# The type table of a graph kernel, built in pairs of receiver blocks

## The chip, the cores and the metric

The kernel runs on one core of a Trainium2 chip. The metric is the device time in microseconds (us). Three runs of the kernel before took 17738.79, 17741.72 and 17743.86 us, so the median is 17741.72 us.

## The reference, cut to what matters

The reference runs four graph layers over 12500 nodes of 64 features and 400000 edges, with a layer normalisation after each. The third layer gives every edge one of 16 weight matrices by its type and sums the products at the edge's receiver:

```
h_src = feat[src]
for r in range(16):
    mask = etypes == r
    msg = msg + h_src * mask[:, None] @ weight[r]      # weight[r] is 64 x 64
out = segment_sum(msg, dst)
```

The kernel turns this round. It first multiplies every node by all 16 matrices and keeps the results as a table in DRAM (the type table). Each edge then gathers the one row of 64 values that belongs to its source and its type. Only the making of that table is touched here.

## The kernel before, in words

Nodes lie in 98 receiver blocks (`WINS`) of 128 nodes (`P`), so `m.x` is 128 partitions x 98 blocks x 64 features (`D`). The program is a row of stages, each with a barrier behind it. The function `middle` (L1394) is the stage between the second layer's edge pass and the third layer's. It does two things at the same time, on seven groups (`BLOCKS`) of 14 receiver blocks (`BK`).

The first is the node work. POOL gathers the attention sums of a group with 14 indirect DMAs (L1452). DVE then runs a chain of 37 operations on the group (L1500 to L1533), each waiting for the one before. At four places (`HANDS`) the chain hands over to ACT: two exponentials (L1542, L1543, hand 0), one exponential (L1545, hand 1), and two square roots (L1547, hands 2 and 3). The exponentials and the roots need different tables of ACT, and a table load stands ahead of hands 0 and 2.

The second is the type table. For each receiver block j, PE turns the 128 x 64 block into 64 x 128 by a transpose (L1581, tile `mi_pt`). ACT copies it to SBUF (L1553, `mi_xT`). PE multiplies it by the 16 matrices laid side by side, as two products of 512 columns (L1591) into the two halves of a PSUM buffer of 1024 columns (`mi_po`, two buffers). ACT copies both halves to SBUF (L1560, `mi_tab`, three buffers). SP stores 128 x 1024 values, 512 KB, to the table (L1439). Each type-table product contracts over 64 rows. Values are f32, and each f32 product shows in the trace as two weight loads (PEld) and two matmul records.

The order is written out by hand on each engine's queue. PE works on the products of block j and then on the transpose of block j+2. The transpose of a group's first block waits until the group's 37 node operations are done (L1578). ACT works on the copy of transpose j+1, then on the two copies of block j, and behind the blocks with j % 14 in 1, 3, 6, 9 on one of the four hands of the next group (L1571, L1572). There it waits for DVE if DVE is not there yet, and everything behind it on ACT's queue waits too. SP waits for the copies of block j and issues its store. Before the stage's loop can begin, group 0 goes through its node work with nothing beside it.

Of the kernel before, what the change touches and what calls it, by code (L numbers as in the profile page):

```python
# [8 lines left out]
F32 = mybir.dt.float32  # L9
# [4 lines left out]
P = 128  # L14
NODES, EDGES, D = 12500, 400000, 64
ETYPES, EDIM, HEADS, HF = 16, 16, 4, 16
HEADS3 = 2
TILES = EDGES // P
WINS = -(-NODES // P)
# [1374 lines left out]
def middle(nc, m, ln_scale, ln_bias, weight):  # L1394
# [4 lines left out]
    BK = 14  # L1399
    BLOCKS = WINS // BK  # L1400
    assert BLOCKS * BK == WINS
    W2 = ETYPES * D
    with ExitStack() as ctx:
        def sb(n, shape, dt=F32):
            return ctx.enter_context(nc.sbuf_tensor(f"mi_{n}", shape, dt))
# [3 lines left out]
        own, low, none, top, fac, den = [sb(n, [P, BK, HEADS]) for n in ("own", "low", "none", "top", "fac", "den")]  # L1409
        mean, var, rstd = [sb(n, [P, BK]) for n in ("mean", "var", "rstd")]  # L1410
        gain, bias = sb("gain", [P, D]), sb("bias", [P, D])
        w_sb, xT, tab = sb("w", [D, ETYPES, D]), sb("xT", [D, 2, P]), sb("tab", [P, 3, W2])
        pt = ctx.enter_context(nc.psum_tensor("mi_pt", [P, 2, 512], F32))
        po = ctx.enter_context(nc.psum_tensor("mi_po", [P, 2, W2], F32))
        s_moves, s_at, s_vecs, s_nodes, s_act, s_turned, s_xT, s_mm, s_tab = [m.sem(f"mi_{n}") for n in (
            "moves_in", "at_chain", "vectors_in", "node_chain", "act", "turned", "xT", "product", "tab")]
        s_in = [m.sem(f"mi_in{b}") for b in range(BLOCKS)]
# [1 line left out]
        s_out = [m.sem(f"mi_out{r}") for r in range(3)]  # L1419
        N_AT, PER = 8, 37  # L1420
# [3 lines left out]
        @block.sync  # L1424
        def _(sp):
            sp.wait_ge(s_at, 1)
            sp.dma_start(last[:, 0:WINS - 1], m.move_d.unsqueeze(0).broadcast_to([P, WINS - 1])).then_inc(s_moves, 16)
            t1 = m.t1_d.rearrange("(j p) w -> p j w", p=P)
            for b in range(BLOCKS):
                js = slice(b * BK, (b + 1) * BK)  # L1430
                sp.dma_start(wn[:, js, :], t1[:, js, 0:D]).then_inc(s_in[b], 16)
                sp.dma_start(m.x[:, js, :], m.x_d[:, js, :]).then_inc(s_in[b], 16)
                if b == 0:
                    sp.dma_start(gain[:], ln_scale.unsqueeze(0).broadcast_to([P, D])).then_inc(s_vecs, 16)
                    sp.dma_start(bias[:], ln_bias.unsqueeze(0).broadcast_to([P, D])).then_inc(s_vecs, 16)
                    sp.dma_start(w_sb[:], weight.rearrange("r i o -> i r o")).then_inc(s_vecs, 16)
            for j in range(WINS):
                sp.wait_ge(s_tab, j + 1)
                sp.dma_start(m.t2_d[j], tab[:, j % 3, :]).then_inc(s_out[j % 3], 16)  # L1439
            for r in range(3):  # L1440
                sp.wait_ge(s_out[r], 16 * len(range(r, WINS, 3)))

        @block.gpsimd
        def _(pool):
# [11 lines left out]
        def _(dve):  # L1456
# [35 lines left out]
            for b in range(BLOCKS):  # L1492
                js = slice(b * BK, (b + 1) * BK)
                y, x = wn[:, js, :], m.x[:, js, :]
                acc = got[:, b % 2]
                acc4 = acc[:, :, 0:HEADS * HC].rearrange("p j (h c) -> p j h c", h=HEADS)
                summed = acc4[:, :, :, HF:HC].rearrange("p j h o -> p j (h o)")
                link.turn(0, b, PER)
                hands.clear()
                link(dve.tensor_tensor(own[:], m.ssr[:, js, 0:HEADS], m.ssr[:, js, HEADS:], ALU.add))  # L1500
                link(dve.scalar_tensor_tensor(out=own[:], in0=own[:], scalar=0.01, in1=own[:], op0=ALU.mult, op1=ALU.max))
                dve.wait_ge(s_got[b % 2], 16 * BK * (b // 2 + 1))
                link(dve.tensor_scalar(none[:], summed, 0.0, -BIG, ALU.is_le, ALU.mult))
                link(dve.tensor_tensor(low[:], acc[:, :, HEADS * HC:ATT], none[:], ALU.add))
                link(dve.tensor_tensor(top[:], low[:], own[:], ALU.max))
                link(dve.tensor_tensor(fac[:], low[:], top[:], ALU.subtract))
                link(dve.tensor_tensor(own[:], own[:], top[:], ALU.subtract))
                hand(b)
                link(dve.tensor_tensor(den[:], summed, fac[:], ALU.mult))
                link(dve.tensor_tensor(den[:], den[:], own[:], ALU.add))  # L1510
                link(dve.reciprocal(den[:], den[:]))
                link(dve.tensor_tensor(fac[:], fac[:], den[:], ALU.mult))
                link(dve.tensor_tensor(own[:], own[:], den[:], ALU.mult))
                link(dve.tensor_tensor(heads(sq[:]), acc4[:, :, :, 0:HF], bc(fac[:], 3, HF), ALU.mult))
                dve.wait_ge(s_in[b], 32)
                link(dve.tensor_tensor(heads(y), heads(y), bc(own[:], 3, HF), ALU.mult))
                link(dve.tensor_tensor(y, y, sq[:], ALU.add))
                link(dve.tensor_scalar(sq[:], y, 0.0, None, ALU.min))
                hand(b)
                link(dve.tensor_scalar(y, y, 0.0, -1.0, ALU.max, ALU.add))  # L1520
                link(dve.tensor_tensor(y, y, sq[:], ALU.add))
                spread(y, b)
                link(dve.tensor_scalar(var[:], var[:], 1.0 / D, LN1_EPS, ALU.mult, ALU.add))
                hand(b)
                scale(y)
                dve.wait_ge(s_vecs, 48)
                link(dve.tensor_tensor(y, y, bc(gain[:], 1, BK), ALU.mult))
                link(dve.tensor_tensor(y, y, bc(bias[:], 1, BK), ALU.add))
                link(dve.tensor_tensor(x, x, y, ALU.add))
                spread(x, b)  # L1530
                link(dve.tensor_scalar(var[:], var[:], 1.0 / D, LN_EPS, ALU.mult, ALU.add))
                hand(b)
                scale(x)  # L1533
                assert link.n == PER and tuple(hands) == HANDS, (link.n, hands)

        @block.scalar
        def _(act):
            def help_nodes(b, h):

                act.wait_ge(s_nodes, b * PER + HANDS[h])  # L1540
                if h == 0:
                    act.activation(fac[:], fac[:], ACT.Exp)  # L1542
                    act.activation(own[:], own[:], ACT.Exp).then_inc(s_act, 1)  # L1543
                elif h == 1:
                    act.activation(sq[:], sq[:], ACT.Exp).then_inc(s_act, 1)  # L1545
                else:
                    act.activation(rstd[:], var[:], ACT.Sqrt).then_inc(s_act, 1)  # L1547

            def turn_out(j):
                act.wait_ge(s_turned, j + 1)  # L1550
                if j >= 2:
                    act.wait_ge(s_mm, j - 1)
                act.copy(xT[:, j % 2, :], pt[0:D, j % 2, 0:P]).then_inc(s_xT, 1)  # L1553

            def take(j):
                act.wait_ge(s_mm, j + 1)
                if j >= 3:
                    act.wait_ge(s_out[j % 3], 16 * (j // 3))
                for k in range(2):
                    ins = act.copy(tab[:, j % 3, k * 512:(k + 1) * 512], po[:, j % 2, k * 512:(k + 1) * 512])  # L1560
                ins.then_inc(s_tab, 1)

            for h in range(4):
                help_nodes(0, h)
            turn_out(0)
            for j in range(WINS):
                if j + 1 < WINS:
                    turn_out(j + 1)
                take(j)
                b, k = j // BK + 1, j % BK  # L1570
                if b < BLOCKS and k in (1, 3, 6, 9):  # L1571
                    help_nodes(b, (1, 3, 6, 9).index(k))  # L1572

        @block.tensor
        def _(pe):
            def turn(j):
                if j % BK == 0:
                    pe.wait_ge(s_nodes, (j // BK + 1) * PER)  # L1578
                if j >= 2:
                    pe.wait_ge(s_xT, j - 1)  # L1580
                pe.transpose(pt[0:D, j % 2, 0:P], m.x[:, j, :], m.ident[:]).then_inc(s_turned, 1)  # L1581

            turn(0)
            turn(1)
            pe.wait_ge(s_vecs, 48)
            for j in range(WINS):
                pe.wait_ge(s_xT, j + 1)
                if j >= 2:
                    pe.wait_ge(s_tab, j - 1)
                for k in range(2):  # L1590
                    ins = pe.matmul(po[:, j % 2, k * 512:(k + 1) * 512], xT[:, j % 2, :],  # L1591
                                    w_sb[:].rearrange("i r o -> i (r o)")[:, k * 512:(k + 1) * 512], start=True, stop=True)
                ins.then_inc(s_mm, 1)
                if j + 2 < WINS:
                    turn(j + 2)


def keep_nodes(nc, m):
# [395 lines left out]
```

## Time and profile before

| what | value |
|---|---|
| median of three runs | 17741.72 us |
| the profiled execution's span | 17739.7 us |
| busy share PE, PEld, DVE, ACT, POOL | 47%, 41%, 52%, 26%, 71% |
| HBM read and written | 719.41 MB, 202.59 MB |
| stores of the type table | 98 of 512.0 KB, median 2.6 us to landing |
| chain that ended last | DVE, ACT and issue, each about 0% of the span |

The profiled execution's own time is known by its span, 17739.7 us, which is 2.0 us below the median and inside the spread of the three runs with the few microseconds around a span. The shares are averages over the whole program and its stages have different limits, so they say little about one stage. The chain that ended last reaches back only through the last stage. The stage in question is some 450 us of the 17740, and it has to be read by its own stretch, about 8713 to 9170 us after the start.

### The profile page before, as it was taken

The numbers are of one execution on the slowest core, as the hardware profiler recorded it, in microseconds if no ns is written. First come the engines' busy times: TensorE is split into PE (matmuls) and PEld (weight loads), VectorE is DVE, ScalarE is ACT, GpSimd is POOL, SyncE is SP. The second block draws the span as 40 slices with busy tenths as digits, with TensorE's granted clock in tenths as the row PEclk, the third lists the DMA queues.
The fourth block names the chain that finished last, engine by engine and source line by source line (L and its number), as shares of the span: only waits on it lengthen the run. The fifth ranks groups of instructions, "written<-read, shape, count | busy, mean of one in ns | idle before, by whom it ended". The sixth has DMA issues, their size and how long they took to land. (4 is left out here: it accounts for less than half of the span.)

```text
span 17739.7 us, 243798 instructions
## 1 busy us (share of the span) xinstructions
PE 8262.1 (47%) x37230; PEld 7307.6 (41%) x37231; DVE 9192.3 (52%) x26728; ACT 4616.2 (26%) x18625; POOL 12572.1 (71%) x13216
## 2 busy tenths in 40 slices
PE   3444433333555555555573333333333444444443
PEld 3444433333455555555433333333332444444443
DVE  4333333333477777777647777633334444444444
ACT  1222222221122222222222111100002444444443
POOL 7777777773477777777537777777773777777775
PEclk9999999999999999999999999999998555555555
DMA  2111111111333333333331111211112222222222
GB/s 59 42 42 42 40 27 26 26 26 21 87 85 85 85 85 85 85 85 85 99 113 27 26 26 30 44 26 26 26 26 39 53 54 53 53 53 54 53 53 46
DMA packets 718643, 930.85 MB, mean 52 GB/s; under 512 B 303438, under 2 KB 329164, under 8 KB 716422
## 3 DMA queue, kind: packets, MB, share of 16 engines
q0 software_dynamic: 423856, 454.56, 14.8%
q1 hardware_dynamic: 294618, 474.69, 8.8%
q14 instruction: 142, 1.16, 0.0%
q8 instruction: 27, 0.44, 0.0%
HBM read 719.41 MB, written 202.59 MB: 52 GB/s over the span
## 5 line engine op out<-in xcount | busy, mean ns | idle before, releaser
L838 POOL DMA_INDIRECT l_rows<-t_d,l_idx_st x3232 | 3108.6, 962 | 1182.5 <-issue 970.0
L1173 POOL DMA_INDIRECT gat_rows<-t_d,gat_idx_st x3232 | 3064.4, 948 | 1006.3 <-issue 965.2
L614 POOL DMA_INDIRECT l_rows<-in_x,l_idx_st x3232 | 3062.7, 948 | 994.6 <-issue 972.1
L1768 POOL DMA_INDIRECT p_rows<-x_d,p_idx_st x3232 | 3061.4, 947 | 993.2 <-issue 965.5
L850 PE MATMUL l_ps<-l_rows,l_oh 128*128 128x64 f32 x6464 | 1483.1, 424 | 2647.6 <-DMA l_rows<-t_d,l_idx_st 1309.3
L626 PE MATMUL l_ps<-l_msg,l_oh 128*128 128x65 f32 x6464 | 1482.2, 421 | 2311.7 <-DVE acc L341 1675.0
L850 PEld LDWEIGHTS l_ps<-l_rows,l_oh 128*128 128x128 f32 x6464 | 1409.2, 331 | 2723.0 <-issue 2574.0
L626 PEld LDWEIGHTS l_ps<-l_msg,l_oh 128*128 128x128 f32 x6464 | 1409.1, 331 | 2394.7 <-DVE acc L341 2181.6
L341 DVE TENSOR_TENSOR acc<-acc,l_ps 128x65 f32 x3232 | 725.2, 224 | 2602.5 <-DVE acc L341 1790.7
L1277 PE MATMUL gat_ps<-gat_msg,gat_oh 128*128 128x72 f32 x6464 | 1488.6, 425 | 1059.4 <-DVE gat_msg L1337 1059.4
L1277 PEld LDWEIGHTS gat_ps<-gat_msg,gat_oh 128*128 128x128 f32 x6464 | 1409.2, 331 | 1176.1 <-DVE gat_tot L1357 1143.0
L1869 DVE TENSOR_TENSOR acc<-acc,p_ps 128x130 f32 x3232 | 940.5, 291 | 1699.8 <-issue 1293.1
L866 DVE TENSOR_TENSOR acc<-acc,l_ps 128x64 f32 x3232 | 713.7, 221 | 1735.8 <-PE l_ps L850 1008.8
L585 ACT ACTIVATE l_msg<-l_rows,l_w_st 128x64 f32<-128x64 f32 x3232 | 814.9, 335 | 3064.4 <-DMA l_rows<-in_x,l_idx_st 3064.4
L1790 ACT ACTIVATE p_msg<-p_rows,p_msg 128x64 f32<-128x64 f32 x6464 | 1586.6, 333 | 13.1
L1823 PE MATMUL p_ps<-p_msg,p_oh 128*128 128x130 f32 x6464 | 1518.9, 428 | 31.9 <-DVE acc L1869 9.4
L1823 PEld LDWEIGHTS p_ps<-p_msg,p_oh 128*128 128x128 f32 x6464 | 1412.4, 330 | 56.3 <-issue 32.7
L309 DVE TENSOR_SCALAR l_oh<-row,l_key_st 128x128 f32<-128x128 f32 x6464 | 1398.4, 307 | 60.6 <-issue 48.4
L1813 PE MATMUL p_pr<-srb,p_ohT 128*128 x3232 | 437.1, 186 | 2079.7 <-DVE p_sc L1858 2060.4
L1813 PEld LDWEIGHTS p_pr<-srb,p_ohT 128*128 128x128 bf16 x3232 | 337.4, 104 | 2255.2 <-issue 2188.4
L1786 ACT ACTIVATE p_msg<-p_sc 128x16 f32<-128x16 f32 x404 | 87.9, 218 | 2289.6 <-DVE p_sc L1858 2289.6
L1357 DVE TENSOR_TENSOR_SCAN gat_tot<-gat_decay,gat_inc 128x612 f32<-128x612 f32 x404 | 578.3, 1432 | 13.9
(304 smaller groups left out, 11705.9 us busy)
## 6 DMA issues: line engine op xcount, KB each, us to landing
cur_d<-gat_cur SPq DMA_DIRECT2D x404, 288.0 KB
gat_keyrow<-keyb_d SPq DMA_DIRECT2D x404, 256.0 KB
p_keyrow<-keyb_d SPq DMA_DIRECT2D x404, 256.0 KB, 3.4
l_rows<-in_x,l_idx_st POOLq DMA_INDIRECT x3232, 2.4
gat_rows<-t_d,gat_idx_st POOLq DMA_INDIRECT x3232
l_rows<-t_d,l_idx_st POOLq DMA_INDIRECT x3232, 2.4
p_rows<-x_d,p_idx_st POOLq DMA_INDIRECT x3232
t_d<-mi_tab SPq DMA_DIRECT2D x98, 512.0 KB, 2.6
```

The source lines that it names most:

```text
L309: ins = dve.tensor_scalar(oh[:, s, :], m.row[:], keys[:, s:s + 1], None, ALU.is_equal)
L585: ins = act.activation(msg[:, r % 2, s, 0:D], rows[:, r, s, :], ACT.Copy, scale=w_st[:, r, s:s + 1])
L614: pool.indirect_dma_start(rows[:, r, s, :], None, table, bass.IndirectOffsetOnAxis(idx_st[:, r, s:s + 1], 0)).then_inc(s_rows[r], 16)
L626: ins = pe.matmul(ps[:, r % 2, s, 0:WD], oh[:, r % 2, s, :], msg[:, r % 2, s, :], start=True, stop=True)
L838: pool.indirect_dma_start(rows[:, r, s, :], None, table, bass.IndirectOffsetOnAxis(idx_st[:, r, s:s + 1], 0)).then_inc(s_rows[r], 16)
L850: ins = pe.matmul(ps[:, r % 2, s, 0:D], oh[:, r % 2, s, :], rows[:, r, s, :], start=True, stop=True)
L1173: pool.indirect_dma_start(rows[:, r, s, :], None, m.t1_d, bass.IndirectOffsetOnAxis(idx_st[:, r, s:s + 1], 0)).then_inc(s_rows[r], 16)
L1277: ins = pe.matmul(ps[:, s, 0:ATT], oh[:, r, s, :], msg[:, r % 2, s, :], start=True, stop=True)
L1768: pool.indirect_dma_start(rows[:, r, s, :], None, m.x3_d, bass.IndirectOffsetOnAxis(idx_st[:, r, s:s + 1], 0)).then_inc(s_rows[r], 16)
L1790: ins = act.activation(msg[:, r % 2, s, h * D:(h + 1) * D], rows[:, r, s, 0:D], ACT.Copy, scale=msg[:, r % 2, s, HEADS3 * D + h:HEADS3 * D ...
L1823: ins = pe.matmul(total(r, s), oh[:, r, s, :], msg[:, r % 2, s, :], start=True, stop=True)
L1869: dve.tensor_tensor(there, there, total(r, s), ALU.add).then_inc(s_acc, 1)
```

## The change

Two receiver blocks are taken together as a pair, 49 pairs in all (7 a group). One transpose turns 128 x 128 values, so the features of the even block end on partitions 0 to 63 and those of the odd block on partitions 64 to 127. The weights are loaded twice, once on each half of the partitions. Each half k of the 1024 columns is computed for both blocks: one product uses rows 0 to 63 of PE's array and the other rows 64 to 127, each into a PSUM bank of its own. There are three such two-bank buffers. ACT copies 1024 columns at a time, one copy for each k. SP stores two blocks at once (1 MB). ACT's hands stand behind the pairs with q % 7 in 0, 1, 3, 4.

```diff
-        w_sb, xT, tab = sb("w", [D, ETYPES, D]), sb("xT", [D, 2, P]), sb("tab", [P, 3, W2])
+        w_sb, xT, tab = sb("w", [2 * D, ETYPES, D]), sb("xT", [2 * D, 2, P]), sb("tab", [P, 3, 2, W2])
-        po = ctx.enter_context(nc.psum_tensor("mi_po", [P, 2, W2], F32))
+        po = ctx.enter_context(nc.psum_tensor("mi_po", [P, 3, 2, 512], F32))
@@ sync
-                    sp.dma_start(w_sb[:], weight.rearrange("r i o -> i r o")).then_inc(s_vecs, 16)
-            for j in range(WINS):
-                sp.wait_ge(s_tab, j + 1)
-                sp.dma_start(m.t2_d[j], tab[:, j % 3, :]).then_inc(s_out[j % 3], 16)
+                    for h in range(2):
+                        sp.dma_start(w_sb[h * D:(h + 1) * D], weight.rearrange("r i o -> i r o")).then_inc(s_vecs, 16)
+            for q in range(PAIRS):
+                sp.wait_ge(s_tab, 2 * q + 2)
+                sp.dma_start(m.t2_d[2 * q:2 * q + 2].rearrange("j p w -> p j w"), tab[:, q % 3]).then_inc(s_out[q % 3], 16)
@@ scalar
-            def take(j):
-                act.wait_ge(s_mm, j + 1)
-                if j >= 3:
-                    act.wait_ge(s_out[j % 3], 16 * (j // 3))
-                for k in range(2):
-                    ins = act.copy(tab[:, j % 3, k * 512:(k + 1) * 512], po[:, j % 2, k * 512:(k + 1) * 512])
-                ins.then_inc(s_tab, 1)
+            def turn_out(q):
+                act.wait_ge(s_turned, q + 1)
+                if q >= 2:
+                    act.wait_ge(s_mm, 2 * (q - 1))
+                act.copy(xT[:, q % 2, :], pt[:, q % 2, 0:P]).then_inc(s_xT, 1)
+            def take(q, k):
+                u = 2 * q + k
+                act.wait_ge(s_mm, u + 1)
+                if k == 0 and q >= 3:
+                    act.wait_ge(s_out[q % 3], 16 * (q // 3))
+                act.copy(tab[:, q % 3, :, k * 512:(k + 1) * 512], po[:, u % 3]).then_inc(s_tab, 1)
@@
-                if b < BLOCKS and k in (1, 3, 6, 9):
-                    help_nodes(b, (1, 3, 6, 9).index(k))
+                if b < BLOCKS and k in (0, 1, 3, 4):
+                    help_nodes(b, (0, 1, 3, 4).index(k))
@@ tensor
-                pe.transpose(pt[0:D, j % 2, 0:P], m.x[:, j, :], m.ident[:]).then_inc(s_turned, 1)
+                pe.transpose(pt[:, q % 2, 0:P], m.x[:, 2 * q:2 * q + 2, :].rearrange("p j d -> p (j d)"), m.ident[:]).then_inc(s_turned, 1)
-                for k in range(2):
-                    ins = pe.matmul(po[:, j % 2, k * 512:(k + 1) * 512], xT[:, j % 2, :],
-                                    w_sb[:].rearrange("i r o -> i (r o)")[:, k * 512:(k + 1) * 512], start=True, stop=True)
-                ins.then_inc(s_mm, 1)
+                for k in range(2):
+                    u = 2 * q + k
+                    if u >= 3:
+                        pe.wait_ge(s_tab, u - 2)
+                    for h in range(2):
+                        rows = slice(h * D, (h + 1) * D)
+                        ins = pe.matmul(po[:, u % 3, h, :], xT[rows, q % 2, :],
+                                        w_sb[rows].rearrange("i r o -> i (r o)")[:, k * 512:(k + 1) * 512], start=True, stop=True)
+                    ins.then_inc(s_mm, 1)
```

## Rows read from the trace of the kernel before

**Rows 1.** Windows view: busy time by engine, clock, DMA; the table's loop.

```profile
8768.00:9168.00 400.00, 397.52 (x490) 126.94 (x490) 143.60 (x222) 144.64 (x336) 67.38 (x70) 1.00 0.35 134
```

**Rows 2.** Timeline, one receiver block: start, length, engine, line, what.

```profile
9101.36 0.42 PE L1581 MATMUL mi_pt<-ident,x 128*64 128x128 f32 x1
...
9101.71 3.78 PE L1591 MATMUL mi_po<-mi_w,mi_xT 64*128 64x512 f32 x4
...
9102.73 0.34 PEld L1591 LDWEIGHTS mi_po<-mi_w,mi_xT 64*128 64x128 f32 x1 [0.52 <-issue]
9103.58 0.34 PEld L1591 LDWEIGHTS mi_po<-mi_w,mi_xT 64*128 64x128 f32 x1 [0.52 <-issue]
...
9105.42 0.42 PE L1581 MATMUL mi_pt<-ident,x 128*64 128x128 f32 x1
9105.53 1.07 ACT L1560 COPY mi_tab<-mi_po 128x512 f32<-128x512 f32 x2 [2.84 <-PE mi_po L1591]
```

**Rows 3.** Timeline, first transposes, last copies, first instruction of the next stage.

```profile
8767.96 0.64 PE L1581 MATMUL mi_pt<-ident,x 128*64 128x128 f32 x2 [67.52 <-DVE x L1490]
...
9165.78 1.07 ACT L1560 COPY mi_tab<-mi_po 128x512 f32<-128x512 f32 x2 [2.34 <-PE mi_po L1591]
9169.95 0.32 SPq L769 DMA_DIRECT2D l_idx<-rel_d  x1
```

**Rows 4.** Waits of the loop: total us, times, longest.

```profile
ACT mi_tab L1560 <- PE mi_po L1591: 253.4, 98, 3.7
...
DVE mi_den L1509 <- ACT mi_own L1543: 123.9, 6, 22.8
DVE mi_rstd L1489 <- ACT mi_rstd L1547: 43.6, 12, 6.4
```

**Rows 5.** Groups by form: busy us, mean ns of one.

```profile
L1560 ACT COPY mi_tab<-mi_po 128x512 f32<-128x512 f32 x196 | 105.2, 588 | 253.4 <-PE mi_po L1591 253.4
L449 ACT COPY n_catT<-n_pt 128x896 f32<-128x896 f32 x14 | 12.7, 905 | 157.3 <-PE n_pt L438 157.3
L438 PEld LDWEIGHTS n_pt<-ident,n_cat 128*128 128x128 f32 x98 | 18.9, 222 | 61.7 <-DVE n_cat L418 61.7
L1581 PEld LDWEIGHTS mi_pt<-ident,x 128*64 128x64 f32 x98 | 12.4, 127 | 212.0 <-issue 144.3 <-DVE x L1490 67.7
```

**Rows 6.** Timeline, ACT's hands and the DVE chain of one group.

```profile
9005.12 1.28 ACT L1542 ACT_TABLE_LOAD   x1
...
9006.91 0.25 DVE L1509 TENSOR_TENSOR mi_den<-mi_got,mi_fac 128x56 f32<-128x56 f32 x1 [22.81 <-ACT mi_own L1543]
...
9011.86 0.63 DVE L1518 TENSOR_SCALAR mi_sq<-mi_wn 128x896 f32<-128x896 f32 x1
...
9013.10 0.96 ACT L1545 ACTIVATE mi_sq<-mi_sq 128x896 f32<-128x896 f32 x1
...
9020.67 0.18 DVE L1523 TENSOR_SCALAR mi_var<-mi_var 128x14 f32<-128x14 f32 x1
...
9027.03 0.24 DVE L1489 RECIPROCAL mi_rstd<-mi_rstd 128x14 f32<-128x14 f32 x1 [6.19 <-ACT mi_rstd L1547]
...
9036.51 0.17 DVE L1531 TENSOR_SCALAR mi_var<-mi_var 128x14 f32<-128x14 f32 x1
...
9038.07 1.09 DVE L1490 TENSOR_TENSOR x<-x,mi_rstd 128x896 f32<-128x896 f32 x1
```

**Rows 7.** DMA view: rate in 0.2 us slices over two stores; the issue's landing.

```profile
GB/s 0 82 389 430 389 451 369 451 62 0 0 0 0 0 0 0 0 0 0 0 0 0 328 471 389 410 369 471 185 0 0 0 0 0 0 0 0 0 0 41
...
t_d<-mi_tab SPq DMA_DIRECT2D x98, 512.0 KB, 2.6
```

**Rows 8.** Windows ahead of the loop and in the last pass; a PE wait there.

```profile
8700.00:8768.00 68.00, 0.48 (x4) 0.28 (x4) 28.81 (x52) 5.33 (x12) 27.33 (x28) 1.00 0.53 120
...
13700.00:13800.00 100.00, 48.68 (x240) 43.62 (x240) 43.41 (x129) 43.30 (x190) 75.62 (x81) 0.58 0.25 53
...
14504.65 1.09 PE L1813 MATMUL p_pr<-srb,p_ohT 128*128 x8 [3.81 <-DVE p_sc L1858]
```

More of the change, by code:

```diff
@@ L1401, in middle @@
     assert BLOCKS * BK == WINS
-    W2 = ETYPES * D
+    W2, PAIRS, BKP = ETYPES * D, WINS // 2, BK // 2
+    assert 2 * BKP == BK and W2 == 2 * 512
     with ExitStack() as ctx:
@@ L1435, in _ @@
                     sp.dma_start(bias[:], ln_bias.unsqueeze(0).broadcast_to([P, D])).then_inc(s_vecs, 16)
-                    sp.dma_start(w_sb[:], weight.rearrange("r i o -> i r o")).then_inc(s_vecs, 16)
-            for j in range(WINS):
-                sp.wait_ge(s_tab, j + 1)
-                sp.dma_start(m.t2_d[j], tab[:, j % 3, :]).then_inc(s_out[j % 3], 16)
+                    for h in range(2):
[3 more added lines that the diff above has]
+                sp.dma_start(m.t2_d[2 * q:2 * q + 2].rearrange("j p w -> p j w"), tab[:, q % 3]).then_inc(s_out[q % 3], 16)
             for r in range(3):
-                sp.wait_ge(s_out[r], 16 * len(range(r, WINS, 3)))
+                sp.wait_ge(s_out[r], 16 * len(range(r, PAIRS, 3)))
         @block.gpsimd
@@ L1525, in _ @@
                 scale(y)
-                dve.wait_ge(s_vecs, 48)
+                dve.wait_ge(s_vecs, 64)
                 link(dve.tensor_tensor(y, y, bc(gain[:], 1, BK), ALU.mult))
@@ L1547, in help_nodes @@
                     act.activation(rstd[:], var[:], ACT.Sqrt).then_inc(s_act, 1)
[L1549 to L1553, printed above, removed]
-            def take(j):
-                act.wait_ge(s_mm, j + 1)
-                if j >= 3:
-                    act.wait_ge(s_out[j % 3], 16 * (j // 3))
-                for k in range(2):
-                    ins = act.copy(tab[:, j % 3, k * 512:(k + 1) * 512], po[:, j % 2, k * 512:(k + 1) * 512])
-                ins.then_inc(s_tab, 1)
+            def turn_out(q):
[9 more added lines that the diff above has]
+                act.copy(tab[:, q % 3, :, k * 512:(k + 1) * 512], po[:, u % 3]).then_inc(s_tab, 1)
             for h in range(4):
@@ L1565, in _ @@
             turn_out(0)
[L1566 to L1570, printed above, removed]
-                if b < BLOCKS and k in (1, 3, 6, 9):
-                    help_nodes(b, (1, 3, 6, 9).index(k))
+            for q in range(PAIRS):
+                if q + 1 < PAIRS:
+                    turn_out(q + 1)
+                take(q, 0)
+                take(q, 1)
+                b, k = q // BKP + 1, q % BKP
+                if b < BLOCKS and k in (0, 1, 3, 4):
+                    help_nodes(b, (0, 1, 3, 4).index(k))
@@ L1574, in _, with turn @@
         @block.tensor
         def _(pe):
[L1576 to L1580, printed above, removed]
-                pe.transpose(pt[0:D, j % 2, 0:P], m.x[:, j, :], m.ident[:]).then_inc(s_turned, 1)
+            def turn(q):
+                if q % BKP == 0:
+                    pe.wait_ge(s_nodes, (q // BKP + 1) * PER)
+                if q >= 2:
+                    pe.wait_ge(s_xT, q - 1)
+                pe.transpose(pt[:, q % 2, 0:P], m.x[:, 2 * q:2 * q + 2, :].rearrange("p j d -> p (j d)"), m.ident[:]).then_inc(s_turned, 1)
@@ L1583, in _ @@
             turn(0)
             turn(1)
[L1585 to L1589, printed above, removed]
-                for k in range(2):
-                    ins = pe.matmul(po[:, j % 2, k * 512:(k + 1) * 512], xT[:, j % 2, :],
-                                    w_sb[:].rearrange("i r o -> i (r o)")[:, k * 512:(k + 1) * 512], start=True, stop=True)
-                ins.then_inc(s_mm, 1)
-                if j + 2 < WINS:
-                    turn(j + 2)
+            pe.wait_ge(s_vecs, 64)
@@ new lines, in _ @@
+            for q in range(PAIRS):
+                pe.wait_ge(s_xT, q + 1)
+                for k in range(2):
+                    u = 2 * q + k
[6 more added lines that the diff above has]
+                    ins.then_inc(s_mm, 1)
+                if q + 2 < PAIRS:
+                    turn(q + 2)
```

## The prediction, made before the changed kernel ran

> **What bounds the kernel now.** The page's busy shares average over all stages, so I read the stage's own stretch. The windows view comes first [rows 1]: in 400 us of the table's loop PE is busy 397.52 us, ACT 144.64, DVE 143.60, POOL 67.38, DMA a third. The reader is to see one full engine there. The timeline of one block comes next [rows 2]: PE's transpose starts at 9101.36 and again at 9105.42, 4.06 us later, and 98 x 4.06 = 397.9 us is the loop. It runs from 8767.96 to the last copy's end at 9165.78 + 1.07 = 9166.85, 398.9 us [rows 3]. The waits view comes last [rows 4]: ACT waited 253.4 us for PE's products, and DVE waited 123.9 and 43.6 us for hands that stand behind those copies on ACT's queue. So PE paces everything, and the node work has slack that only PE's slowness gives it.
>
> **One block on PE, taken apart** [rows 2]. A product record starts each 9103.58 - 9102.73 = 0.85 us; I call this a pass, T. Four passes are 3.41 us. The first weight load shows for 9102.73 - 9101.71 - 0.85 = 0.17 us. The transpose holds PE 9101.71 - 9101.36 = 0.35 us. The rest of 4.06, 0.13 us, is the drain between products and transpose. Extras besides passes are 0.65 us a block.
>
> **Transposes in pairs.** 98 become 49. One now loads 128 columns instead of 64: 0.222 against 0.127 us [rows 5], so extras are 0.65 + 0.10 = 0.75 us a pair, where two blocks paid 1.30. That alone is 49 x 0.55 = 27 us of PE.
>
> **Products on two halves of the rows.** The number of passes stays: eight a pair. The trace has no two products on different row halves, so the cost lies between two ends. If they don't overlap at all, a pair is 8T + 0.75 = 7.58 us. If each half works for itself and starts stay in program order, the order (half 0 pass a, b, half 1 pass a, b) lets half 1's first pass go with half 0's second, and half 1's second with the next product's first: two passes each T, one T to fill, 5T = 4.27, a pair of 5.0 us. Nothing of the rows is shared: operands lie on other partitions, results in other banks, and the eight loads, 0.34 us each if one at a time [rows 2], are 2.7 us and fit beside 4.27. I take the lower end, 5.0. Between them lies the case in which a load for the other half starts only when the pass ahead has started: about a third of a microsecond before three of the changes of half, a pair of 6.0. Below 5.0, if the transpose need not drain and the fill vanishes, 4T + 0.65 = 4.06.
>
> The Trainium skill ("TensorE: Matmul & The Clock Gate", Part 3: Packing small matmuls) says that matmuls in different row groups run side by side, starting in order a few ns apart. No row here shows it; by that rule the pair is the 5.0 above.
>
> **Copies by ACT.** Each pair has two copies of 1024 columns and one of 128. From 512 columns in 588 ns and 896 in 905 ns [rows 5], 1024 take about 1.0 us; two and the 0.25 of the transpose's copy are 2.3 us of 5.0. They are beside PE. The skill ("TensorEngine Tiling (Array Packing)", PSUM Bottleneck) warns that emptying PSUM may bound after such a speedup; the trace's 2.3 of 5.0 speaks against it here, unless a pair fell under 2.3 us.
>
> **Stores.** A store of 512 KB moves at 370 to 470 GB/s for some 1.3 us and lands in 2.6 us [rows 7]; 1 MB should land in about 3.9 us, and three buffers give it about 10. Hidden, except the last: +1.3 us at the end. The second load of the weights is issued in SP's first series, while group 0's node work runs (the 67.52 us wait of [rows 3]): 0; uncovered it would be under one store's 2.6 us. SP's issues fall from 98 to 49, and SP only waits: 0.
>
> **The node work becomes late.** With PE at 5.0, seven pairs take 35 us where 14 blocks took 57. Now the DVE chain and ACT's place matter [rows 6]. From hand 0's exponentials (9006.40, after the table load) DVE starts at 9006.91 and ends its part at 9012.49; hand 1 takes 0.96; then DVE runs to 9020.85; after hand 2 from 9027.03 to 9036.68; after hand 3, 0.27 + 1.09 (9037.80 to 9039.16). Hand 2 and what follows, to the end of the group: 0.3 + 9.65 + 0.3 + 1.36 = 11.7 us. Hand 3 stands behind pair 4, one pair after hand 2, so ACT will stand there for about 10 us where a pair lasts 5: DVE is the limit, PE runs out of copied transposes and idles about 4 us. And PE's transpose of the next group's first pair stands behind pair 5's products and ahead of pair 6's, and waits for that end. From the end of a group's nodes to the next: PE does the pairs 6, 0, 1, 2, 3 (5 x 5.0; hands 0 and 1 are ready in time, 6.1 us apart), then 0.25 us to ACT [the copy starts at 9105.53, the last pass ends by 9105.28, rows 2], the copy 1.0, the root's table load 1.28, and the 11.7: 25 + 14.3 = 39.3 us. POOL's 14 gathers (14 x 1.25 us pitch) have two groups' time: hidden.
>
> **Sum.** With a pair of P: the first group's nodes end at 0.8 + 4P + 14.2 = 35.0; five times 39.3 = 196.5; then eight pairs (the last of group 5 and seven) and the last copy, 8P + 1 = 41. Together 272.5 us against 398.9: -126.4, and +1.3 for the last store, -125. From the span 17739.7 that is 17614.7; the median stands 2.0 above it, so **17617 us, 0.70% faster**. In general the loop is 37P + 87.5, unless P is over 7.1, where PE bounds it again with 49P.
>
> **Rivals.**
> *Loads don't run ahead (P = 6.0).* 37 x 6.0 + 87.5 = 309.5: -89 + 1.3 = -88, 17654. For: in [rows 2] the next load starts exactly when the pass ahead of it starts. Against: there both use the same rows and must wait for the spare weights to be taken.
> *The change doesn't do what it says (P = 7.58).* The passes go one after another. 49 x 7.58 = 371.4, +1.3 for the store: -26, 17716. For: no overlap of two products is in the trace, and f32 products come as two passes that may bind the array. Against: nothing shared.
> *The clock falls, slower.* PE, full until now, idles about 4 us once a group. In the last pass PE waits 3.81 us again and again, and the granted clock is 0.58 [rows 8]. If the loop goes to the lower level, 1.2 GHz, T and the extras double: P = 10.0, 49 x 10.0 = 490, +91 us, 17833. It decides from a clock of 5.0 / 8.14 = 0.61, where a pair is what two blocks were (398.9 / 49). Against: in the 68 us ahead of the loop PE was busy 0.48 us and the clock stayed 1.00 [rows 8], and passes were at 0.85 from the start; the 4 us come once in 39, not once in 10. The skill (same page as above, Why this matters for your kernels) says that idle gaps between matmul bursts drop the clock to half; the two windows of [rows 8] go one each way, which is why this rival keeps a chance.
>
> **How the numbers follow.** Overlap at P near 5: 0.52. Loads not ahead: 0.20. No overlap: 0.21. Clock falls: 0.05, and 0.02 for the unknown. A measurement of this kernel tells about 0.2%, 35 us, from no change. The no-overlap case is 0.15% and so is within it. Faster by over 0.2%: 0.52 + 0.20 + 0.01 = 0.73; within: 0.20; slower: 0.07. The range: the low end is P = 4.2 (37 x 4.2 + 87.5 = 243, -155 + 1 = -154), 17588; the high end has to take in the no-overlap case, or over 2 in 10 would be left out: 17718.
>
> **What would show it.** Right: L1591 has 392 records still, and their starts come in twos; the loop lasts near 272 us; PE's waits hold about 4 us six times, released by ACT's copy of a transpose or DVE's last L1490; ACT's idle time before L1547 is 5 us and more. Wrong: a pass every 0.85 us with no two together (no overlap); starts in twos but a load in front of each change of half (loads not ahead); granted clock under 1 in the loop. The stages behind should keep their lengths within 1 or 2 us; if the time moves and the loop doesn't, the prediction is wrong in its place as well.

## The result

The changed kernel takes 17573.57 us (four runs, 17571.45 to 17607.6) against 17740.76 before, a ratio of 0.991 (95% interval 0.9897 to 0.9922). A second set of runs gave 17593.48 against 17762.97, 0.9905 (0.9888 to 0.9921). That is 167 to 169 us less. I had forecast 125 less and a range that ended at 17588, so the gain is larger than I allowed for: the direction was right and the size was not.

Runs of one and the same kernel differ by up to 36 us, and most of that lies outside the change. Source view of one gather, minimum/median/maximum ns; the kernel before first, then the changed one in the profile at hand, a 17607.6 us run:

```profile
L614 POOL DMA_INDIRECT l_rows<-in_x,l_idx_st x3232: 940/944/1062, 164.7 to 4211.0; - x191
```

```profile
L614 POOL DMA_INDIRECT l_rows<-in_x,l_idx_st x3232: 940/947/1066, 165.4 to 4221.0; - x191
```

In every profile the median of POOL's gathers is either 944 ns or 947 ns. There are four lines of 3232 gathers each, and their busy time adds up to 12297 us in the first of these profiles and 12323 us in the second, 25 us more. The loop begins 23 us later in the second (8791.03 against 8767.96), though the stages ahead of it are the same. So the gathers account for most of the 34 us that this run took more than its three fellows, and the rest stays open. Both lengths occur with the old loop and with the new one (947 ns in the run below with real values on 128 rows, 944 ns in the run with hand 0 earlier). I therefore compare the length of the table's loop, from the first transpose to the end of the last copy, and not spans.

### The profile page after: what moved, and what is told of

The parts are those of the page before. It is cut to its first block and busy times, and to the rows that moved or that the text cites. A ratio compares the mean times of both kernels' runs of the same rounds, so it can differ in the third digit from the quotient of the medians.

```text
span 17605.5 us, 243358 instructions
## 1 busy us (share of the span) xinstructions
PE 8004.2 (45%) x37181; PEld 7228.0 (41%) x37182; DVE 9187.0 (52%) x26728; ACT 4600.4 (26%) x18478; POOL 12604.2 (72%) x13216
## 5 line engine op out<-in xcount | busy, mean ns | idle before, releaser
L795 ACT COPY l_idx_st<-l_idx 128x8 uint32<-128x8 uint32 (+1 forms) x404 | 79.0, 196 | 1943.4 <-DMA l_rows<-t_d,l_idx_st 1815.8
```

## The profile after

Timeline of the changed kernel's loop: its start, a pair late in it, its end, and the first instruction of the next stage. These answer to [rows 2] and [rows 3].

```profile
8791.03 0.69 PE L1583 MATMUL mi_pt<-ident,x 128*128 128x128 f32 x2 [67.55 <-DVE x L1492]
8791.95 3.78 PE L1596 MATMUL mi_po<-mi_w,mi_xT 64*128 64x512 f32 x8 [0.23 <-ACT mi_xT L1555]
8795.66 0.47 PE L1583 MATMUL mi_pt<-ident,x 128*128 128x128 f32 x1
8796.06 2.08 PE L1596 MATMUL mi_po<-mi_w,mi_xT 64*128 64x512 f32 x8
...
9003.56 0.33 PE L1583 MATMUL mi_pt<-ident,x 128*128 128x128 f32 x1
9003.82 1.99 PE L1596 MATMUL mi_po<-mi_w,mi_xT 64*128 64x512 f32 x8
...
9004.63 0.28 ACT L1555 COPY mi_xT<-mi_pt 128x128 f32<-128x128 f32 x1
...
9004.99 1.93 ACT L1562 COPY mi_tab<-mi_po 128x1024 f32<-128x1024 f32 x2
...
9005.74 0.33 PE L1583 MATMUL mi_pt<-ident,x 128*128 128x128 f32 x1
...
9018.22 1.93 ACT L1562 COPY mi_tab<-mi_po 128x1024 f32<-128x1024 f32 x2 [0.54 <-DMA t_d<-mi_tab]
9025.99 0.33 SPq L769 DMA_DIRECT2D l_idx<-rel_d  x1
```

The loop lasts 9018.22 + 1.93 - 8791.03 = 229.1 us where it was 398.9. That is 170 us, the whole effect. The same eight product records take two different times: 3.78 us for the first pair, 1.99 to 2.08 us for the next and for the late ones. From transpose to transpose a pair is 9005.74 - 9003.56 = 2.18 us; I had taken 5.0.

Windows view of the same kernel (busy us of PE, PEld, DVE, ACT, POOL, then granted clock, DMA share, GB/s). It answers to [rows 1]:

```profile
8791.00:8796.50 5.50, 5.24 (x13) 2.12 (x15) 1.54 (x7) 2.22 (x4) 3.78 (x4) 1.00 0.10 20
8796.50:8803.00 6.50, 4.20 (x18) 1.26 (x14) 4.18 (x8) 3.93 (x7) 5.03 (x5) 1.00 0.79 285
...
8911.00:8915.00 4.00, 4.00 (x11) 1.25 (x11) 3.83 (x6) 3.12 (x5) 1.91 (x2) 0.50 0.56 199
...
8923.00:8927.00 4.00, 0.00 (x0) 0.00 (x0) 3.86 (x5) 0.00 (x0) 0.00 (x0) 0.50 0.00 0
...
8791.00:9021.00 230.00, 137.50 (x441) 48.27 (x441) 143.94 (x222) 127.94 (x189) 73.05 (x70) 0.78 0.61 229
9000.00:9020.00 20.00, 17.00 (x66) 5.60 (x64) 0.00 (x0) 16.38 (x22) 0.00 (x0) 0.97 0.92 364
...
9200.00:9300.00 100.00, 34.61 (x152) 32.98 (x152) 76.50 (x193) 22.22 (x40) 75.61 (x81) 0.50 0.15 26
```

PE is no longer full: 137.5 of 230 us. The clock column says 1.00 for the first pair (slow) and for the second (fast) alike, and 0.50 at 8911, where a pair is slow again. So the array was at its lower level, 1.2 GHz, in the first pair and rose to 2.4 GHz after it; the 1.00 ahead of that rise is what the column prints before the first change it has on record. The profile page's clock line in 40 slices, the kernel before and then the changed one:

```profile
PEclk9999999999999999999999999999998555555555
```

```profile
PEclk9999999999999999999965555555555555565555
```

In the kernel before the first change comes only in the last quarter of the span, in the changed kernel within this loop. The passes of the kernel before took 0.85 us [rows 2]. In the changed kernel the weight loads of one half start 0.86 us apart (8911.55 and 8912.41, in the fence below) where the clock column, which by then has a record, says 0.50. So the whole loop of the kernel before ran at 1.2 GHz under a column that says 1.00 [rows 1].

Timeline of the changed kernel, one group's hands and chain; these answer to [rows 6]:

```profile
8894.46 0.47 PE L1583 MATMUL mi_pt<-ident,x 128*128 128x128 f32 x1 [9.27 <-DVE x L1492]
...
8894.86 3.79 PE L1596 MATMUL mi_po<-mi_w,mi_xT 64*128 64x512 f32 x8
...
8901.05 1.99 PE L1596 MATMUL mi_po<-mi_w,mi_xT 64*128 64x512 f32 x8
...
8903.28 0.25 ACT L1544 ACTIVATE mi_fac<-mi_fac 128x56 f32<-128x56 f32 x1
...
8909.38 0.95 ACT L1547 ACTIVATE mi_sq<-mi_sq 128x896 f32<-128x896 f32 x1 [3.73 <-DVE mi_sq L1520]
...
8910.54 3.78 PE L1596 MATMUL mi_po<-mi_w,mi_xT 64*128 64x512 f32 x8 [4.36 <-ACT mi_xT L1555]
...
8911.55 0.34 PEld L1596 LDWEIGHTS mi_po<-mi_w,mi_xT 64*128 64x128 f32 x2 [0.51 <-ACT mi_tab L1562]
...
8912.41 0.34 PEld L1596 LDWEIGHTS mi_po<-mi_w,mi_xT 64*128 64x128 f32 x2 [0.51 <-issue]
...
8917.28 0.21 ACT L1549 ACTIVATE mi_rstd<-mi_var 128x14 f32<-128x14 f32 x1 [0.59 <-DVE mi_var L1525]
...
8927.28 0.21 ACT L1549 ACTIVATE mi_rstd<-mi_var 128x14 f32<-128x14 f32 x1 [7.80 <-DVE mi_var L1533]
...
8929.02 0.47 PE L1583 MATMUL mi_pt<-ident,x 128*128 128x128 f32 x1 [9.27 <-DVE x L1492]
```

A group takes 8929.02 - 8894.46 = 34.6 us. ACT waits for DVE at hands 1, 2 and 3, and PE waits 9.27 us for the end of the nodes. The bound is now DVE's chain with its hands, and two pairs of PE's lie on it: hand 0 stands behind pair 0, so pair 6 of the group before (8894.86) and pair 0 have to pass first. From the start of pair 1's products (8901.05) to the end of the group (8929.02) it is 28.0 us. Behind PE's waits of 9.27 us and 4.36 us the next pair is slow again (3.79 at 8894.86, 3.78 at 8910.54).

Waits view of the changed kernel's loop (us, times, longest); it answers to [rows 4]:

```profile
PE mi_pt L1583 <- DVE x L1492: 123.6, 7, 67.5
...
ACT mi_rstd L1549 <- DVE mi_var L1533: 47.2, 6, 8.2
DVE mi_den L1511 <- ACT mi_own L1545: 44.7, 6, 8.6
```

PE's wait for DVE, 123.6 us, has 67.5 in front of the loop and 56 in it, six times about 9 us. ACT's wait for products, 253.4 us before, is 23.5 us.

## The experiments

Two questions stood open: what woke the clock, and how the 170 us divide into transposes in pairs, clock, and halves side by side.

**The change again.** No edit.

> The changed kernel once more, for a second profile. Its loop (first transpose to last copy) took 229 us in the profile at hand, against 398.9 before. If the 170 us taken from the loop are the whole effect, the loop is again 227 to 231 us and the time 17570 to 17576. The profiled execution at hand lasted 17607.6 while its three fellows lasted 17571 to 17574; if those 34 us came from stages the change doesn't touch, they are gone from this profile.

Measured: 17593.48 us, ratio 0.9905 (0.9888 to 0.9921); loop 8784.9 to 9013.3, 228.4 us. So the loop repeats within 1 us. The time missed the 17570 to 17576 that I expected. The extra time did not go with the profile: all runs of this set, those of the kernel before too, were about 20 us longer, and POOL's gathers had the 947 ns again.

**Both products on one half.**

```diff
-                        rows = slice(h * D, (h + 1) * D)
+                        rows = slice(0, D)
```

> The changed kernel with both products on rows 0 to 63 (the odd block of each pair gets the even block's products: part of the computation is left out). Theory A, rows wake the clock: PE runs at its lower level (1.2 GHz) as in the kernel before and stays there because only half of the rows work; eight passes of 0.85 us one after another and 0.5 for the transpose are 7.3 to 7.5 us a pair, the loop 360 to 370 us, the time 17705 to 17715. Rival B, the clock rises for another reason (the paired copies, the three buffers, the pauses): passes of 0.43 us one after another, 3.9 us a pair, the loop 225 to 240 us, the time 17570 to 17585. Rival C, the halves don't matter because the products are not side by side at all: same time as the changed kernel.

Measured: 17732.86 us, ratio 0.9983 (0.9974 to 0.9993). Timeline of one pair, and the windows view of the loop:

```profile
9125.29 0.47 PE L1583 MATMUL mi_pt<-ident,x 128*128 128x128 f32 x1
9125.69 7.19 PE L1596 MATMUL mi_po<-mi_w,mi_xT 64*128 64x512 f32 x8
9132.81 0.47 PE L1583 MATMUL mi_pt<-ident,x 128*128 128x128 f32 x1
...
8786.10:9155.80 369.70, 368.43 (x441) 131.37 (x441) 143.54 (x222) 132.02 (x189) 66.87 (x70) 1.00 0.38 143
```

A pair takes 7.52 us and the loop 369.7 us, as theory A said; the absolute time lies 20 us above the figure I gave, and in the same set so does the kernel before (17762.97 against 17741). Three things follow. The halves side by side are real, since without them a pair is eight passes one after another. The clock stays low although PE is busy 368 of 370 us: eight records take 7.19 us, 0.85 us each and the end of the last, and the 1.00 of the clock column is again no reading. So PE's being full did not by itself raise the clock. And pairing the transposes, with the larger copies, stores and third buffer, is worth 398.9 - 369.7 = 29 us.

**The kernel before, padded to 128 rows with zeros.** Nothing side by side, all else as before.

```diff
-        w_sb, xT, tab = sb("w", [D, ETYPES, D]), sb("xT", [D, 2, P]), sb("tab", [P, 3, W2])
+        w_sb, xT, tab = sb("w", [2 * D, ETYPES, D]), sb("xT", [2 * D, 2, P]), sb("tab", [P, 3, W2])
...
-                    sp.dma_start(w_sb[:], weight.rearrange("r i o -> i r o")).then_inc(s_vecs, 16)
+                    sp.dma_start(w_sb[0:D], weight.rearrange("r i o -> i r o")).then_inc(s_vecs, 16)
...
+            dve.memset(w_sb[D:2 * D], 0.0).then_inc(s_zero, 1)
+            dve.memset(xT[D:2 * D], 0.0).then_inc(s_zero, 1)
...
-                act.copy(xT[:, j % 2, :], pt[0:D, j % 2, 0:P]).then_inc(s_xT, 1)
+                act.copy(xT[0:D, j % 2, :], pt[0:D, j % 2, 0:P]).then_inc(s_xT, 1)
...
+            pe.wait_ge(s_zero, 2)
```

> The kernel before, with the contraction padded from 64 to 128 rows by zeros (weights and transposed block are zero on partitions 64 to 127). Nothing is side by side. Theory A in the form that addressed rows wake the clock: passes 0.43 us, a block 2.1 us, the loop bound by the node chain, 215 to 245 us, time 17560 to 17590, as good as the change. Theory A in the form that zeros don't count: passes stay at 0.85 us, loop 399, time 17741. Rival, only side-by-side products make the pass short: also 17741.

Measured: 17627.96 us, ratio 0.9924 (0.9908 to 0.9941). Timeline of the loop's start:

```profile
8770.77 3.75 PE L1595 MATMUL mi_po<-mi_w,mi_xT 128*128 128x512 f32 x4 [0.23 <-ACT mi_xT L1556]
8774.32 0.42 PE L1584 MATMUL mi_pt<-ident,x 128*64 128x128 f32 x1
8774.53 2.65 PE L1595 MATMUL mi_po<-mi_w,mi_xT 128*128 128x512 f32 x4
8777.02 0.27 PE L1584 MATMUL mi_pt<-ident,x 128*64 128x128 f32 x1
8777.13 1.88 PE L1595 MATMUL mi_po<-mi_w,mi_xT 128*128 128x512 f32 x4
```

Four records go from 3.75 to 2.65 to 1.88 us: the clock rises during the second block. The loop is 265.4 us (8769.9 to 9035.3). With the arithmetic of the kernel before and multiplications by zero added, 133.5 us of the 398.9 are gone. My upper figure for the loop was 245; the group's first blocks, slow after each wait, and the hands at their old places make the rest plausible, and no run took them apart.

**The same with real values on the second 64 rows.** Each transpose takes its pair, the weights lie twice:

```diff
+                    for h in range(2):
+                        sp.dma_start(w_sb[h * D:(h + 1) * D], weight.rearrange("r i o -> i r o")).then_inc(s_vecs, 16)
...
-                act.copy(xT[:, j % 2, :], pt[0:D, j % 2, 0:P]).then_inc(s_xT, 1)
+                act.copy(xT[:, j % 2, :], pt[:, j % 2, 0:P]).then_inc(s_xT, 1)
...
-                pe.transpose(pt[0:D, j % 2, 0:P], m.x[:, j, :], m.ident[:]).then_inc(s_turned, 1)
+                i = j - j % 2
+                pe.transpose(pt[:, j % 2, 0:P], m.x[:, i:i + 2, :].rearrange("p j d -> p (j d)"), m.ident[:]).then_inc(s_turned, 1)
```

> The kernel before, contracting over 128 rows with real values: each block's transpose takes its pair of blocks, the weights lie on both halves, so each result is the sum over two blocks (the computation is changed). Theory A: the clock rises, passes 0.43 us, loop 215 to 245 us, time 17560 to 17590. Rival, only side-by-side products make the pass short: passes 0.85 us, block 4.16 us, loop 408, time 17750.

Measured: 17627.74 us, ratio 0.9923 (0.9907 to 0.994); loop 8787.1 to 9051.8, 264.7 us. Zeros and real values woke the clock alike: what mattered in these runs was that each product ran over 128 rows, not what was in them. The size missed my 215 to 245 as above.

**The change without side by side, clock free.** Each product contracts over 128 rows, the other half's weights zero.

```diff
-        w_sb, xT, tab = sb("w", [2 * D, ETYPES, D]), ...
+        w_sb, xT, tab = sb("w", [2 * D, 2, ETYPES, D]), ...
...
-                        sp.dma_start(w_sb[h * D:(h + 1) * D], weight.rearrange("r i o -> i r o")).then_inc(s_vecs, 16)
+                        sp.dma_start(w_sb[h * D:(h + 1) * D, h], weight.rearrange("r i o -> i r o")).then_inc(s_vecs, 16)
...
+            for h in range(2):
+                dve.memset(w_sb[h * D:(h + 1) * D, 1 - h], 0.0).then_inc(s_zero, 1)
...
-                        ins = pe.matmul(po[:, u % 3, h, :], xT[rows, q % 2, :],
-                                        w_sb[rows].rearrange("i r o -> i (r o)")[:, k * 512:(k + 1) * 512], start=True, stop=True)
+                        ins = pe.matmul(po[:, u % 3, h, :], xT[:, q % 2, :],
+                                        w_sb[:, h].rearrange("i r o -> i (r o)")[:, k * 512:(k + 1) * 512], start=True, stop=True)
```

> The changed kernel, but each product contracts over all 128 rows and the weights of the other half are zero: pairs, buffers, copies, hands and stores are as in the change, the clock is free to rise, only the running side by side is gone. Theory: pairs take 8 passes of 0.43 us and 0.5 us at the upper clock, 3.9 us, and about 7.4 at the lower one, against 2.2 and 4.1 with the halves side by side. The loop is 228 us if the side-by-side gives nothing (the node chain hides it), 280 if all of PE's time counted; I expect between, 250 to 265, as in the kernel before with 128 rows (265), since pairs 6 and 0 of each group lie on the chain at the lower clock and cost 3.3 and 1.7 us more each.

Measured: 17606.2 us, ratio 0.992 (0.9903 to 0.9936); loop 8769.8 to 9023.1, 253.3 us, inside what was expected. Timeline of a late pair:

```profile
9011.33 0.27 PE L1586 MATMUL mi_pt<-ident,x 128*128 128x128 f32 x1
9011.44 3.60 PE L1599 MATMUL mi_po<-mi_w,mi_xT 128*128 128x512 f32 x8
9014.87 0.27 PE L1586 MATMUL mi_pt<-ident,x 128*128 128x128 f32 x1
```

A pair is 3.54 us, against 2.18 side by side. This run and the one-half run issue as many products one after another and differ in the rows that each of them uses, 128 or 64. So, taken in this order, the clock is worth 369.7 - 253.3 = 116 us, and side by side 253.3 - 228.4 = 25 us on top. With the 29 us of pairing: 29 + 116 + 25 = 170, the whole of it. The order matters, because each of the two alone nearly brings the loop down to the node chain. With the halves side by side first and the clock still low, the loop would be about 251 us (an estimate, worked out in the next section from the changed kernel's trace): then side by side is worth 369.7 - 251 = 119 us, and the clock the last 23.

**Hand 0 one pair earlier.**

```diff
+            help_nodes(1, 0)
             for q in range(PAIRS):
...
-                if b < BLOCKS and k in (0, 1, 3, 4):
-                    help_nodes(b, (0, 1, 3, 4).index(k))
+                if b < BLOCKS and k in (1, 3, 4):
+                    help_nodes(b, (1, 3, 4).index(k) + 1)
+                if b + 1 < BLOCKS and k == BKP - 1:
+                    help_nodes(b + 1, 0)
```

> The changed kernel with hand 0 of each group one pair earlier, behind pair 6 of the group before, the others behind pairs 1, 3, 4. Theory (node chain bounds the loop: end of nodes, transpose, pairs 6 and 0, copy, then hand 0 to the end of nodes, 34.5 us a group): one pair and its copy leave the chain, 2.2 to 3 us a group, loop 228 to about 212, time 14 to 18 us less than the change. Rival (PE or ACT bounds the loop by its own work): no change.

Measured: 17563.31 us, ratio 0.9896 (0.9879 to 0.9912); loop 8773.0 to 8985.7, 212.7 us. That is 15.7 us less than the change's loop, as the theory of the chain says.

**A group's first transposes behind pair 6.**

```diff
-                if q + 1 < PAIRS:
+                edge = q % BKP == BKP - 1
+                if q + 1 < PAIRS and not edge:
                     turn_out(q + 1)
                 take(q, 0)
                 take(q, 1)
+                if q + 1 < PAIRS and edge:
+                    turn_out(q + 1)
...
-                if q + 2 < PAIRS:
-                    turn(q + 2)
+                if q % BKP == BKP - 1 and q + 1 < PAIRS:
+                    turn(q + 1)
+                    turn(q + 2)
+                elif q + 2 < PAIRS and q % BKP != BKP - 2:
+                    turn(q + 2)
```

> The changed kernel with the transposes of a group's first two pairs behind pair 6's products instead of ahead of them (and ACT's copy of the turned pair behind pair 6's copies). Theory: pair 6, which runs at the lower clock after PE's wait and costs 4.1 us, no longer lies behind the wait for the node work; the copy of the transpose and one change of order come in, 0.5 us. 3.5 us a group, loop 228 to about 208, 20 us less than the change. Rival (PE or ACT bounds by its own work): no change.

Measured: 17578.01 us, ratio 0.9904 (0.9887 to 0.992); loop 8771.0 to 8998.3, 227.3 us: a miss, 1 us where 20 were expected. Timeline:

```profile
8905.48 0.21 ACT L1549 ACTIVATE mi_rstd<-mi_var 128x14 f32<-128x14 f32 x1 [7.81 <-DVE mi_var L1533]
8905.60 0.25 ACT L1555 COPY mi_xT<-mi_pt 128x128 f32<-128x128 f32 x1
...
8905.90 3.78 PE L1599 MATMUL mi_po<-mi_w,mi_xT 64*128 64x512 f32 x8 [7.96 <-ACT mi_xT L1555]
```

Pair 6 no longer waits for the transpose of the next group, but its own turned values are copied by ACT, and that copy stands behind hand 3. PE's wait only changed its releaser, from DVE to ACT, and pair 6 is still slow.

**Both, hands 1 to 3 behind pairs 1, 3 and 5.** With hand 3 behind pair 5, pair 6's turned values are copied ahead of it. The edits of the two runs above are in it too; shown is what differs in the hands.

```diff
-                if b < BLOCKS and k in (0, 1, 3, 4):
-                    help_nodes(b, (0, 1, 3, 4).index(k))
+                if b < BLOCKS and k in (1, 3, 5):
+                    help_nodes(b, (1, 3, 5).index(k) + 1)
+                if b + 1 < BLOCKS and k == BKP - 1:
+                    help_nodes(b + 1, 0)
```

> Both of these, with hands 1 to 3 behind pairs 1, 3, 5. Theory: nothing but the chain itself is left between the end of one group's nodes and the next, 25.6 us of DVE and hands, the table load and the copies it waits behind, 28 to 30 us a group; loop 185 to 200, 30 to 40 us less than the change, about 0.2%. Rival: ACT's own work (2.3 us a pair and its hands) becomes the bound, loop 205 to 215.

Measured: 17541.15 us, ratio 0.9883 (0.9867 to 0.99), 208 us under the kernel before in its set. Timeline of one group's ends, and the windows view of the loop:

```profile
8911.43 0.69 PE L1589 MATMUL mi_pt<-ident,x 128*128 128x128 f32 x2 [7.28 <-DVE x L1492]
...
8939.13 0.69 PE L1589 MATMUL mi_pt<-ident,x 128*128 128x128 f32 x2 [7.28 <-DVE x L1492]
...
8771.80:8959.70 187.90, 126.62 (x441) 44.99 (x441) 143.69 (x222) 126.80 (x189) 76.18 (x70) 0.85 0.74 279
```

A group is 27.7 us, the loop 187.9 us, 40 less than the change: the fastest version of the study. DVE is busy 143.7 of 187.9 us, and what is left of a group is close to the chain itself.

## Why the prediction was wrong, step by step

Two terms of the sum failed, and both are in the length P of a pair, 5.0 us. The pass T was carried over at 0.85 us because the clock column read 1.00, and the fill of one T was added. In their place the trace shows no fill (4.11 us a pair at the same clock) and passes of half the length once the clock had risen (2.18 us a pair).

*What bounds the kernel: right, with the clock misread.* PE paced the loop. But the step that took a pass for 0.85 us in the new kernel too rested on the clock of 1.00 in [rows 1] and [rows 8], which was no reading at all. The array stood at 1.2 GHz, and the change took it to 2.4. I had a rival for a fall of the clock and none for a rise. The two windows of [rows 8] that I weighed against each other for it could not decide it, since the 1.00 of the first was no reading either. The rule of the Trainium skill named there (page "TensorE: Matmul & The Clock Gate", section Why this matters for your kernels: gaps between bursts of matmuls cost the clock) is borne out in the loop after: behind PE's wait of 9.27 us the pair takes 3.79 us again. It just starts from a fast clock that the kernel before never had in this loop.

*Transposes in pairs: right.* 27 us on PE forecast, 29 measured with the larger copies and stores beside them.

*Products on two halves: the right mechanism, mis-sized twice.* I counted one T to fill, 5T. At the lower clock the first pair's products start at 8791.95 and the next transpose at 8795.66, 3.71 us later: 4T (3.41) and 0.3, so no fill. From products to products that is 8796.06 - 8791.95 = 4.11 us instead of 5.0. I had named this end (4T + 0.65 = 4.06) and not taken it. Then T itself halves, and the pair is 2.18.

*Copies:* 1.0 us forecast for 1024 columns, 1.017 measured. The exception that the prediction named, a pair under 2.3 us, came about: at 2.18 us a pair ACT is as full as PE, with 0.28 us for the turned values and 1.93 for the two copies (9004.63, 9004.99). Over the whole loop this cost little, as the chain bounds it: PE's products waited 1.0 us for such copies. *Stores:* forecast 3.9 us to landing and hidden; 4.2 measured, but at 2.18 us a pair they are no longer free. In the last 20 us DMA is 0.92 busy and ACT waits for stores (0.54 us in the row at 9018.22). The tail to the next stage is 5.8 us where it was 3.1, +2.7 against my +1.3.

*The node work becomes late: right, and it hides most of the error; the general formula doesn't hold for short pairs.* ACT stood 7.8 us at hand 3 (about 10 forecast), and six waits of PE for DVE came as told, 9.3 us instead of 4 because PE was faster. The formula 37P + 87.5 is a different matter. It puts five pairs on the way from one group's end to the next, which holds only while ACT comes to hand 2 later than DVE. Below a pair of about 4.7 us DVE is the later one, and the way is two pairs and a fixed part, the 0.4 us ahead of pair 6's products and the 28.0 us from the start of pair 1's to the group's end (28.0 us too, 8925.74 to 8953.76, in the run in which every product takes all 128 rows). Its other limit, 7.1, should have been 87.5 / 12 = 7.3. With the measured P = 2.18 the formula gives 168 us, and the loop took 228 to 229.

From the changed kernel's trace I estimate the loop with the halves side by side and the clock held low: the first group ends 33.1 us after the loop's start as it did, five groups follow of 0.4 + 2 x 4.11 + 28.0 = 36.6 us, and then eight pairs and the last copies, about 35. Together that is about 251 us. So of the 44 us by which the loop beat the forecast of 272.5, about 21 are the fill that isn't there, and about 23 the clock, because the chain doesn't let PE use more of it. This split is worked out, not measured: no run had the halves side by side with the clock held low.

*The rivals.* No overlap was priced at 371 us of loop, and the one-half run measured 369.7. Loads not running ahead, 6.0 us a pair, is out: at the same clock a pair took 4.11. The clock stood at the lower level from the start, which is where the rival of the falling clock would have ended; its price doubled a pass that was already the slow one. The low end of the range, P = 4.2, was worked out with the same formula, at 243 us of loop. By the estimate of 251 us above, the time at the lower clock would have been about 17596 us, inside the range. So by this estimate it is the rise of the clock that carried it out.

## What to carry to other kernels

Check the clock column against the length of a known pass before resting anything on it: here it printed 1.00 ahead of its first recorded change while the passes had the length of 1.2 GHz. A matmul stream that contracts over 64 rows may sit at 1.2 GHz while PE is full; zeros on the other 64 rows alone took 133 us off this loop, where pairing the transposes took 29. Before a formula is used at the far end of its range, ask which wait would end last there. Once the bound has gone, the hands and transposes that were placed for the old pace are the next thing to move: here they were worth 40 us more.

## What the runs showed of the hardware

- With f32 products on 64 rows PE stayed at 1.2 GHz through 370 us and 399 us of full work (a record every 0.85 us). The same products on 128 rows, with zeros or with values, rose to 2.4 GHz (with zeros 3.75, 2.65 and 1.88 us for the four records of the first three blocks).
- Two products on different halves of the rows run fully side by side even as two-record f32 products: eight records in 3.71 us at 1.2 GHz, and a pair each 2.18 us at 2.4, against 7.52 and 3.54 one after another. The Trainium skill ("TensorE: Matmul & The Clock Gate", Part 3: Packing small matmuls) says that matmuls of different row groups overlap; the traces agree, though the fill of one pass that the prediction added did not show.
- Weight loads follow the clock too: the median record was 334 ns before and 187 ns after.
- The median of POOL's gather records is 944 or 947 ns by run. Over the whole kernel the gathers' busy time differed by 25 us between two such profiles, about a seventh of what the change gave.
